# A four-layer network with expert layers: the cosine attention of layer 0 rewritten to work on groups of four heads, with one maximum instruction for each group

## Time and profile before

| | us |
|---|---|
| time, median of 3 | 2106.35 (2100.89 to 2110.09) |
| the profiled execution's own time | 2109.53 |
| its span in the trace | 2107.4 |
| TensorE (PE) busy | 1736.1 (82%) |
| VectorE (DVE) busy | 1175.9 (56%) |
| ScalarE (ACT) busy | 806.9 (38%) |
| GpSimd (POOL) busy | 269.7 (13%) |

### The profile page before, as it was taken

How to read it: one execution, slowest core, us unless ns; L and a number is a source line. 1 busy time by engine, 2 the same in 40 slices (tenths; PEclk the granted TensorE clock), 3 DMA queues, 4 the chain that set the end, 5 groups by cost and what they waited for, 6 DMA issues and landing times. The chain is left out here.

```text
span 2107.4 us, 33509 instructions
## 1 busy us (share of the span) xinstructions
PE 1736.1 (82%) x12058; PEld 1248.1 (59%) x12058; DVE 1175.9 (56%) x2272; ACT 806.9 (38%) x1847; POOL 269.7 (13%) x308
## 2 busy tenths in 40 slices
PE   0399999999585929996899999996886895599977
PEld 0145566666364616664788888885664564366654
DVE  3356666665665254665666666665675223455552
ACT  1144444454171315663333333333663121155540
POOL 0000000000001012000222223221110101222210
PEclk7699999999896868997999999997997798599995
DMA  4200000000311111000111111112332301100000
GB/s 148 94 8 8 9 8 7 7 0 0 131 58 29 55 53 34 20 13 22 50 49 41 40 40 40 41 39 71 111 105 74 138 28 39 50 23 16 9 10 18
DMA packets 71294, 91.47 MB, mean 43 GB/s; under 512 B 9670, under 2 KB 61640, under 8 KB 71116
## 3 DMA queue, kind: packets, MB, share of 16 engines
q1 hardware_dynamic: 69548, 82.60, 12.7%
q0 software_dynamic: 1536, 3.67, 0.5%
q10 hardware_dynamic: 96, 3.67, 0.5%
HBM read 83.50 MB, written 10.09 MB: 44 GB/s over the span
## 5 line engine op out<-in xcount | busy, mean ns | idle before, releaser
L1336 DVE TENSOR_REDUCE a_nmax<-ps 112x2 f32<-112x750 f32 x192 | 171.2, 933 | 115.2 <-PE ps L1170 72.9
L1257 ACT ACTIVATE a_probs<-ps,a_nmax 112x375 f32<-112x375 f32 x384 | 188.8, 590 | 15.8 <-DVE a_nmax L1336 15.8
L1187 PEld LDWEIGHTS ps<-ident,a_probs 112*125 112x125 f32 x1152 | 145.1, 190 | 66.0 <-issue 45.4
L1927 PE MATMUL ps<-e_x_high,e_w_high 128*114 128x448 f32 (+1 forms) x432 | 160.8, 372 | 23.9 <-DVE e_down_low L2052 14.5
L1187 PE MATMUL ps<-ident,a_probs 112*125 112x112 f32 x1152 | 172.6, 286 | 1.1 <-ACT a_probs L1257 1.1
L1928 PE MATMUL ps<-e_x_low,e_w_high 128*114 128x448 f32 (+1 forms) x432 | 159.2, 368 | 0.0
L1929 PE MATMUL ps<-e_x_high,e_w_low 128*114 128x448 f32 (+1 forms) x432 | 159.1, 368 | 0.0
L222 PE MATMUL ps<-ident,xn 112*128 112x112 f32 x144 | 29.2, 397 | 148.2 <-DVE xn L182 136.7
L1986 ACT ACTIVATE e_sig<-ps 114x448 f32<-114x448 f32 (+1 forms) x108 | 58.6, 542 | 217.1 <-PE ps L1929 217.1
L1264 ACT ACTIVATE a_probsT<-ps 125x336 f32<-125x336 f32 x192 | 76.3, 448 | 138.2 <-PE ps L1187 138.2
L2026 DVE TENSOR_TENSOR e_gated<-ps,e_sig 114x448 f32<-114x448 f32 (+1 forms) x108 | 67.0, 620 | 106.9 <-ACT e_sig L1986 106.9
(11 more groups left out here) (364 smaller groups left out, 3624.1 us busy)
## 6 DMA issues: line engine op xcount, KB each, us to landing
e_w<-in_L_ffn_W SPq DMA_DIRECT2D x16, 1024.0 KB, 10.0
e_w_loaded<-in_L_ffn_W SPq DMA_DIRECT2D x36, 341.0 KB
e_w<-in_L_ffn_w SPq DMA_DIRECT2D x16, 512.0 KB, 8.5
a_cT<-in_ctxT SPq DMA_DIRECT2D x16, 375.0 KB, 3.0
e_down_loaded<-in_L_ffn_W SPq DMA_DIRECT2D x18, 228.0 KB
sorted_x<-in_zeros ACTq DMA_DIRECT2D x2, 1792.0 KB, 12.4
e_x_tile<-sorted_x SPq DMA_DIRECT2D x14, 256.0 KB, 2.9
sorted_y<-e_o_tile SPq DMA_DIRECT2D x28, 128.0 KB, 1.7
```

The source lines that it names most:

```text
L1187: last = nc.tensor.transpose(ps[0:KT, TURN[at % 2], t * TQ:(t + 1) * TQ], probs[:, at % 8, t * KT:(t + 1) * KT], ident[0:TQ, 0:TQ])
L1257: nc.scalar.activation(probs[:, (4 * i + j) % 8, :], ps[0:TQ, j, 0:CK], ACT.Exp, bias=nmax[:, i % 8, j:j + 1]).then_inc(exped, 1)
L1336: nc.vector.tensor_reduce(nmax[:, i % 8, 2 * pair:2 * pair + 2], ps[0:TQ, 2 * pair:2 * pair + 2, 0:CK], AX.X, ALU.max, negate=True).then_i ...
L1927: nc.tensor.matmul(out, left[0], right[0], start=start, stop=False)
```

```diff
@@ -256,710 +256,402 @@
 
...
+def cosine64(nc, core, tag, A, xnT, before, out, clear):
+    HD, G, GROUPS_ALL, INNER, NK = 64, 4, 4 * B, 1024, CK + 1
+    TURN, OUT, PIECE = 4, 5, (6, 7)
+    ROWS = (KT, KT, KT + 1)
+    first = ["c0", "c1", "q0", "q1"] + [f"k{i}" for i in range(6)] + [f"v{i}" for i in range(6)] + ["a0", "a1"] + [f"t{i}" for i in range(8)]
+    places = [["c0", "c1", "q0", "q1", "k0", "k1"], ["k2", "k3", "k4", "k5"], ["v0", "v1", "R0", "v2", "R1", "v3"],
+              ["v4", "O0", "v5", "a0", "a1"] + [f"t{i}" for i in range(8)]]
...
+        qT = [sb(f"qT{p}", [P, 8, TQ]) for p in range(2)]
+        probs, probsT = sb("probs", [TQ, 8, NK]), sb("probsT", [KT + 1, 8, 3 * TQ])
+        nmax, sums, inv = sb("nmax", [TQ, 8, 4]), sb("sums", [TQ, 2, H]), sb("inv", [TQ, H])
...
+                if n >= 2:
+                    sp.wait_ge(cn_ready, n - 1)
+                sp.dma_start(cx[:, n % 2, :, :], A["ctx"][n].rearrange("(t p) d -> p t d", p=KT)).then_inc(ctx_ready[n % 2], 16)
+                if n == 2:
+                    for to, src in clear:
+                        sp.dma_start(to, src).then_inc(zeroed, 16)
+            sp.wait_ge(zeroed, 16 * len(clear))
-        if clear:
-            @block.scalar
-            def _(act):
-                for to, src in clear:
-                    act.dma_start(to, src).then_inc(zeroed, 16)
...
+            def normal(n):
+                pool.wait_ge(norm_ready, n + 1)
+                if n:
+                    pool.wait_ge(piece_ready, number["c1", n - 1] + 1)
+                for t in range(3):
+                    last = g_.tensor_scalar(cn[:, t, :], cx[:, n % 2, t, :], cmv[:, n % 2, t, 0:1], inv_norm[:, 4 * H + t:4 * H + t + 1], ALU.subtract, ALU.mult)
+                last.then_inc(cn_ready, 1)
+            normal(0)
             for n in range(B):
+                for j in range(8):
+                    rows, tokens = tokens_of(j)
+                    pool.wait_ge(tok_ready, 8 * n + j + 1)
+                    if 8 * n + j >= 4:
+                        pool.wait_ge(summed, 8 * n + j - 3)
+                    g_.tensor_tensor(sq[0:rows, j % 4, :], tokens, tokens, ALU.mult).then_inc(sq_ready, 1)
+                pool.wait_ge(norm_ready, n + 2)
+                q_rows = q_tok[:].rearrange("p (h d) -> p h d", d=HD)
+                g_.tensor_tensor(q_rows, q_rows, bcast(inv_norm[0:TQ, 0:H], 2, HD), ALU.mult).then_inc(q_scaled, 1)
+                if n + 1 < B:
+                    normal(n + 1)
+                if n:
+                    pool.wait_ge(inv_ready, n)
                     if n >= 2:
+                        pool.wait_ge(piece_ready, number["R1", n - 2] + 1)
+                    g_.tensor_copy(inv_wide[:], bcast(inv[:], 2, HD)).then_inc(wide_ready, 1)
...
+            def scores(i):
+                n, g = divmod(i, G)
+                p = n % 2
+                for need in ((f"t{2 * g + 1}", n), (f"t{2 * g}", n)) + (((f"a{g // 2}", n),) if g % 2 == 0 else ()):
+                    pe.wait_ge(piece_read[bank_of(need)], reads(need))
+                if i:
+                    pe.wait_ge(exped, 4 * i)
+                for j in range(4):
+                    rows = slice(64 * (j % 2), 64 * (j % 2) + 64)
+                    last = nc.tensor.matmul(ps[0:TQ, j, 0:NK], qT[p][rows, 2 * g + j // 2, :], kT[p][rows, 2 * g + j // 2, :], start=True, stop=True)
+                    if j % 2:
+                        last.then_inc(scored, 1)
...
-                    last = nc.tensor.matmul(ps[0:TQ, k % 4, 0:nk], qm[p][:, k, :], kT[p][:, k // per_half, :], start=True, stop=True)
...
+            for i in range(STEPS):
+                todo = pieces(i)
+                if i < GROUPS_ALL:
+                    scores(i)
+                for j in range(4):
+                    if 1 <= i <= GROUPS_ALL:
+                        turn(i - 1, j)
+                    if j == 2 and 2 <= i <= GROUPS_ALL + 1:
+                        values(i - 2)
+                    for name, n in todo[j:j + 1]:
+                        piece(name, n)
+                for name, n in todo[4:]:
+                    piece(name, n)
...
+            def exp(i, j):
+                if j == 0:
+                    act.wait_ge(max_ready, i + 1)
+                p, h = i // G % 2, 4 * (i % G) + j
+                if i % G == 0 and j == 0 and i >= 2 * G:
+                    act.wait_ge(inv_ready, i // G - 1)
+                nc.scalar.activation(probs[:, (4 * i + j) % 8, :], ps[0:TQ, j, 0:NK], ACT.Exp, bias=nmax[:, i % 8, j:j + 1],
+                                     accum_out=sums[:, p, h:h + 1]).then_inc(exped, 1)
+            def copy_turned(i, j):
+                at = 4 * i + j
+                act.wait_ge(turned, at + 1)
+                if j == 0 and i >= 2:
+                    act.wait_ge(heads_ready, i - 1)
+                nc.scalar.activation(probsT[:, at % 8, :], ps[0:KT + 1, TURN, 0:3 * TQ], ACT.Copy).then_inc(copied_act, 1)
...
+            for i in range(STEPS):
+                todo = pieces(i)
+                for j in range(4):
+                    if 1 <= i <= GROUPS_ALL and j < 2:
+                        copy_turned(i - 1, j)
+                    if i < GROUPS_ALL and j >= 2:
+                        exp(i, 2 * j - 4)
+                        exp(i, 2 * j - 3)
+                    if j == 2 and 2 <= i <= GROUPS_ALL + 1 and (i - 2) % 2:
+                        copy_heads(i - 2)
...
+            def context(n):
+                p = n % 2
+                dve.wait_ge(ctx_ready[p], 16 * (n // 2 + 1))
+                if n >= 2:
+                    dve.wait_ge(cn_ready, n - 1)
+                for t in range(3):
+                    v_.bn_stats(stats[:, p, t, :], cx[:, p, t, :]).then_inc(stats_ready, 1)
+                for t in range(3):
+                    dve.wait_ge(stats_ready, 3 * n + t + 1)
+                    v_.bn_aggr(cmv[:, p, t, :], stats[:, p, t, :]).then_inc(mv_ready, 1)
+                dve.wait_ge(mv_ready, 3 * n + 3)
+                if n:
+                    dve.wait_ge(root_ready, n)
+                v_.tensor_scalar(floored[:, 4 * H:4 * H + 3], cmv[:, p, :, 1], LN_EPS, None, ALU.add).then_inc(var_ready, 1)
+            def inverse_norms(k):
+                at = slice(0 if k else 4 * H, 4 * H + 3)
+                dve.wait_ge(root_ready, k + 1)
+                if k:
+                    dve.wait_ge(cn_ready, k)
+                if k > 1:
+                    dve.wait_ge(q_scaled, k - 1)
+                v_.reciprocal(inv_norm[:, at], root[:, at]).then_inc(norm_ready, 1)
...
+                elif name[0] == "a":
+                    v_.tensor_scalar(qT[p][:, 4 * i:4 * i + 4, :].rearrange("p i q -> p (i q)"), bank[:, 0:4 * TQ], head_gain[:, 0:1], None,
+                                     ALU.mult).then_inc(piece_read[at % 2], 1)
...
-                if k < H and k % 2:
-                    dve.wait_ge(scores_ready, H * n + k + 1)
-                    nc.vector.tensor_reduce(nmax[:, p, k - 1:k + 1], ps[0:TQ, (k - 1) % 4:(k - 1) % 4 + 2, 0:nk], AX.X, ALU.max,
-                                            negate=True).then_inc(max_ready, 1)
...
+            for i in range(STEPS):
+                todo = pieces(i)
+                if i < GROUPS_ALL:
+                    dve.wait_ge(scored, 2 * i + 2)
+                    v_.tensor_reduce(nmax[:, i % 8, :], ps[0:TQ, 0:4, 0:NK], AX.X, ALU.max, negate=True).then_inc(max_ready, 1)
+                if i >= G and i % G == 0:
+                    inverse(i // G - 1)
+                if i % G == 1 and i // G + 2 < B:
+                    context(i // G + 2)
+                for j in range(4):
+                    if 1 <= i <= GROUPS_ALL and j >= 2:
+                        copy_turned(i - 1, j)
...
-def context_stats(nc, core, tag, A, cmv, crs):
...
-                sp.dma_start(rows[:, 6 * q:6 * q + 6, :],
-                             A["ctx"][2 * q:2 * q + 2].rearrange("b (t p) d -> p (b t) d", p=KT)).then_inc(landed[q], 16)
...
-            attention(nc, core, "a0", "cosine", {**const, **sub("L0_xattn_", dict(
+            cosine64(nc, core, "a0", {**const, **sub("L0_xattn_", dict(
...
-                x, gate(0), xn, xnT, first_normal, out=y, clear=[(t, A["zeros"]) for t in sorted_x])
+                xnT, first_normal, y, [(t, A["zeros"]) for t in sorted_x])
...
+    r["mask2"] = np.full((P, 1), 8, f32)
```

More of the change, by code:

```diff
@@ L537, in _, with piece @@
+            pool.wait_ge(inv_ready, B)
+            pool.wait_ge(piece_ready, number["R1", B - 2] + 1)
+            g_.tensor_copy(inv_wide[:], bcast(inv[:], 2, HD)).then_inc(wide_ready, 1)
         @block.tensor
         def _(pe):
-            def piece(name, m, line, p):
-                b, value = place(name, line)
-                bank = ps[:, PIECE_BANKS[b], :]
-                pe.wait_ge(piece_read[b], value - 1)
-                kind, i = name[0], int(name[1:] or 0)
-                if kind == "R":
-                    if i == 0:
```

(163 more changed lines are left out.)

675 lines of the change are left out of this document (99 added, 576 removed).

## The result

The changed kernel takes 2093.48 us (median of 7, 2085.10 to 2097.38) where the kernel before takes 2106.44 in the same rounds: ratio 0.9937, 95% interval 0.9916 to 0.9958. The forecast was 2036 us, with a range from 2014 to 2066.

The account below looks back on a forecast made before the run. TensorE's throughput was taken to bound the bulk of the attention, with TensorE idle in the stretch before it. Sum: 2106 - 41 (start) - 32 (steady part) + 3 (last element) = 2036 us, range 2014 to 2066.

Parts of the forecast that it names:

- the start: Before the attention: 34 us statistics stage goes, first rows land in about 5 us instead of 16, about 4 back; together about 41.
- the steady part: Attention's bulk over 7 elements: 4.5 us saved in each, 5 by score matmuls less half a us, about 32 us.
- the last element: Attention's end, nothing beside the scores: scores, maximum, four exponentials in order, four maxima in one maybe 1.7 us; costs about 3.
- The score matmuls: Steady attention: two halves at once take at best half of 32 x 419 ns, 6.7 us an element; 5 counted.
- half a microsecond lost an element: Steady attention: half a us lost where t0 to t7 stand in a row and wait for ScalarE's copies.
- late squares on GpSimd: Serial groups of four hold TensorE 5 us a group over 32 groups: +160 against -73, about 2193 us; slower 0.03.
- VectorE's smaller load: Steady part of the attention: fewer VectorE instructions buy nothing.

## Why the prediction was wrong

The change was forecast to take 70 us off, 41 at the start and 32 in the steady part with 3 given back at the end, and took 13 off. In the profiled executions it is 35.1 off at the start, 18.3 more in the middle stretch of seven batch elements, 2.0 more in the last element. The main cause of the measured outcome is that pair: a start 35 us shorter, of which the new order of the middle gives 18 back. The score matmuls on two halves of the array save 35 us in the middle, and 53 are lost in it: to waits (TensorE idle for 30.7 us there, 1.25 before), to slower rows of transposes, and to three short falls of TensorE's clock (an estimated 4 to 5 us).

**The start: 41 us forecast, 35.1 measured; what was missing is a later first layer norm.** The stage that took the statistics of all context rows is gone, and with it 34.9 us (from the issue of its load at 28.01 to that of the null row's at 62.88), as forecast (34). But everything from the first layer norm on starts 4.3 us later (15.64, before 11.37): the changed kernel asks for all four weight matrices ahead of the small tensors, and the issue of the next load took 6.05 us in place of 1.35. All seven profiles of kernels with that order have this issue at 5.5 to 6.1 us; no run put the order back. So the null row's stage begins 30.6 us earlier. It takes 6.0 us in place of 5.3. The first context rows are waited for 5.7 us in place of 15.5, 9.8 gained (forecast 11). Before, 3.6 MB of zeros were under way beside them (262 GB/s moved from 68.2 to 83.7 us, 80 in the wait of the changed kernel), which I take for the cause, though no run put the zeros back. From the rows' arrival to the first transpose it takes 5.7 us in place of 1.2: 4.5 back (forecast 4), of which GpSimd's three normalising instructions are 3.63 where VectorE took 1.06. 30.6 - 0.7 + 9.8 - 4.5 = 35.2.

**The score matmuls: right.** The forecast was 5 us an element from two heads on two halves of the array. Start to start, a group's eight records take 1.45 us; four heads before took 2.7 (0.72 and 0.63 us by turns), four groups an element: 5.0 us. With the scores put back on 128 rows the kernel took 2128.6 us, 35 more than the changed kernel and 22 more than the kernel before, and its middle stretch was 31 us longer; of the 4.5 us more in each steady element 4.3 are the score matmuls. So this term is worth the whole gain of the change and more. The Trainium skill, "TensorEngine Tiling (Array Packing)", section "Theoretical Speedup", puts it at up to twice for a dimension of at most 64; the trace has 2.7 to 1.45, a factor of 1.9, and 2.53 to 1.45, a factor of 1.7, against the same order with 128 rows.

**The step that failed: that TensorE would run on through the new order with half a microsecond lost an element.** An element of the steady part took 54.97 us before; now four of the six take 57.44 and two take 59.14. With the 5.0 saved, 57.44 makes 7.5 us of new losses in each, and start times of TensorE account for 7.3 of them. About 2.1 go where it waits for VectorE's copy of a turn (the transposed probabilities of one head), and 2.0 where another turn and a late projection of the values wait for ScalarE. Another 2.4 go in the row of ten pieces that transpose queries and keys (5.8 us; 3.4 by the length of such transposes where no copy is waited for), for which the forecast had its half microsecond, and 0.8 at the two context transposes. The argument for few losses was VectorE at 37 and ScalarE at 28 us of 60, and that has no bearing on them: each engine works through its list in order, and a copy that TensorE needs in the third group stood behind 4.07 us of key scalings on VectorE, another behind a root with its load of a function table on ScalarE. VectorE was even less busy than before (215.65 us of the middle in place of 241.66).

**What the forecast had nothing for: TensorE's clock.** The stretch before had no wait and a granted clock of 1.00 throughout. In the changed kernel TensorE waited for 1.46 and 1.90 us within 5 us in each of the six steady elements, and in two of them the clock then fell to the lower level (0.50, 3.4 us long); it fell once more in the first element, after a wait of 1.77. The two long elements cost 1.7 us each more than the others. The first took 48.5 us, and 47.7 and 46.9 in two kernels where the clock did not fall in it. So the three falls are 4 to 5 us, by estimate, of the 18 that the middle lost. The same waits passed four times without a fall. With the maxima in two instructions the waits were the same and two falls came in the middle, with the key transposes spread one; of the three kernels without the 1.90 us wait one had no fall there and two had one. That a given wait brings a fall is not shown.

**The one of them that was undone: GpSimd beside VectorE.** Key scaling and query scaling are both products of two tensors in SBUF. Where both engines ran one, VectorE's first took 1.226 us, GpSimd's 2.94 in place of 1.90, and VectorE's second 2.926 in place of 1.22, and it ended 1.1 us after GpSimd's. With the queries scaled by VectorE instead, and nothing else moved, the pair took 2.36 us, TensorE's wait fell from 1.90 to 0.19 us, a steady element took 55.74 us in place of 57.44 and the kernel 2078.2. With the queries left on GpSimd and the key scalings moved behind the copies an element took 55.30 and the kernel 2077.8. Two edits that have only that stall in common take 1.7 and 2.1 us off each steady element, of the 7.5 lost in it, and so this cause is shown, not only argued. It is a quarter of the losses, not all of them: six times 1.7 or 2.1 is 10 to 13 us, and the rest of the 15 and 16 us by which these two kernels' middle stretches are shorter stands with clock falls that did not come. The Trainium skill, "SBUF — State Buffer", section "Who interferes with whom", has it as a rule: a VectorE instruction with two SBUF inputs and a GpSimd instruction that reads SBUF exclude each other, and "Issue order, not op shape, decides who blocks". By that rule the trace agrees: VectorE's first starts 0.04 us ahead and is not slowed, GpSimd then keeps VectorE's second waiting until it is done. The forecast read the moves to GpSimd as work off the path; the way to a slower kernel that it considered was late squares on GpSimd, and these hold nothing here: the last square of an element ends at 332.17 us, and VectorE comes to its sum only at 333.47, behind a maximum.

**The rest of the losses was not recovered.** With the square root taken later on ScalarE (behind the second eviction of projected values) and the keys later too, the time was 2075.4 us, 2 us under the keys alone: the 1.46 us wait left the turn and came back as 1.8 us for the eviction of the third piece of projected values. With the key transposes spread over the last quarter of the element the time was 2096.9, as the changed kernel's, and an element took 58.12 us, 0.7 more: ScalarE's evictions of the keys stood behind its exponentials. Both leave ScalarE's list with the same two table loads, four exponentials and evictions in that part of an element. That ScalarE's order is what binds there is how I read these waits; an order that frees it was not tried.

**The last element: 3 us more forecast, 2.0 measured, in part by luck.** TensorE's clock fell for 3.4 us in it too (from 511.5 us), and half of that is 1.7 us; with the clock at 1.00, as in the profile of the kernel with the queries scaled by VectorE, the stretch took 41.4 us against 41.0 before the change. Here no projections stand beside the scores, and scores, maxima and exponentials follow each other: one maximum took 1.72 us as forecast (1.7). With two maxima of two heads in place of the one of four the kernel took 2090.6 us and its middle stretch 396.0: the same as the changed kernel. That VectorE's smaller load buys nothing in the steady part was right too.

## To carry to other kernels

Room in an engine's average is not room at one place of its list: before a rewrite is credited with a saving on the bound engine, follow for one period which instruction of the other engines frees each bank, and what stands ahead of it. Work moved to GpSimd is not free where it runs beside a VectorE instruction with two SBUF inputs: one such meeting cost 1.7 us in each element here. A start-up stage that only waits for a load is worth as much as a saving in every loop pass, but see what else the rewrite moves ahead of it: the order of the loads took back 4.3 of 34.9 us. Before the change TensorE never waited in the middle and kept its full clock there; a forecast that lets waits in should leave room for falls of the clock.

## What the runs showed of the hardware

- GpSimd's product of 112x1024 took 1.90 us by itself and 2.94 beside VectorE's; VectorE's product of 125x1024 took 1.22 us by itself and 2.93 when it was issued while GpSimd's ran.
- With the queries scaled by VectorE, GpSimd's three 125x256 instructions with one tensor input took 3.63 us alone and 6.04 to 6.99 beside VectorE's products, while these stayed between 1.214 and 1.227 us over 24 of them. GpSimd's first instruction started 0.13 us behind a pair of products and took 3.24 us, to 1.0 us past the end of the pair: the length is that of a wait for both, where GpSimd's product of 112x1024 in the changed kernel ran ahead of the second.
- VectorE's sums over a tile (125x512, one input) took 0.67 to 0.69 us each, before with GpSimd idle and after with GpSimd squaring beside it.
- TensorE's clock fell from 2.4 to 1.2 GHz (granted 0.50) for 3.4 us behind waits of 1.46 and 1.90 us within 5 us, in two elements of six with these same waits; an element with such a fall took 59.14 us, one without 57.44.
- The issue of one small load took 1.35 us behind one weight matrix of 1 MB and 5.5 to 6.1 us behind four.
- A change of ScalarE's function table took 1.28 us, with 0.02 us or less to the instructions on both sides (evictions end at 337.93, the load is at 337.95, the exponential at 339.24). The Trainium skill, "ScalarE: Activation LUTs", section "What ACT_TABLE_LOAD costs", has 1283 ns for the load, which agrees, and some 1380 ns more of drain, which the gaps of 0.02 us around these loads do not show; the measurement decides.
